# A two-round masked-product and Mamba-2 kernel: base scalars for all rows at once, the D term on TensorE, C zero-padded, the state product moved, the polynomial as one scan

**Trace summary.** One profiled execution on the slowest core, in us unless ns is written; L12 is line 12 of the kernel. 1 busy time (PEld: TensorE's weight loads), 2 busy tenths in 40 slices (PEclk: granted clock), 3 DMA queues, 4 the chain that ended last, 5 costly groups with the idle time before them and its releaser, 6 DMA issues.

```text
span 969.2 us, 22060 instructions
## 1 busy us (share of the span) xinstructions
PE 867.0 (89%) x6586; PEld 770.7 (80%) x6586; DVE 773.7 (80%) x2094; ACT 604.3 (62%) x1058; POOL 642.0 (66%) x1365
## 2 busy tenths in 40 slices
PE   3978999989989999559899898999999989899976
PEld 2668999989989999549788787878787878787744
DVE  7468999979989996576989787887777779798772
ACT  6576788868778885336665555565555656566531
POOL 4460666646665667886778787878786777777842
PEclk9779999999999999859999999999998999999955
DMA  6366787968778676001111111111111111110000
GB/s 193 114 204 231 240 281 211 316 211 266 264 217 284 199 266 202 1 23 59 56 38 55 47 45 44 46 54 35 37 49 35 51 38 55 35 36 12 4 6 9
DMA packets 97403, 110.74 MB, mean 114 GB/s; under 512 B 6320, under 2 KB 89136, under 8 KB 97328
## 3 DMA queue, kind: packets, MB, share of 16 engines
q1 hardware_dynamic: 97328, 109.75, 35.5%
HBM read 90.85 MB, written 18.87 MB: 113 GB/s over the span
## 4 chain that ended last, share of the span: by engine, by line
POOL 46%; PE 17%; issue 15%; DVE 9%; ACT 6%; DMA 5%; POOLq 1%; DVEq 0%; ACTq 0%; SPq 0%
POOL featw L522 5%; PE accA L1277 4%; DMA adj_in<-in_adj_dram 4%; PE accC L1287 4%; ACT edges L997 3%; POOL adj_in L557 3%; POOL f_rows L559 3%; PE ps L1217 2%; POOL adj_in L561 2%; POOL featw L520 2%; POOL featw L525 2%; POOL ywork L563 2%; POOL adj_in L526 2%; POOL f_rows L570 2%; DVE code L661 2%
## 5 line engine op out<-in xcount | busy, mean ns | idle before, releaser
L1277 PE MATMUL accA<-Y,maskA 128*128 128x260 f32 (+1 forms) x2048 | 318.0, 299 | 31.4 <-DVE Y L640 18.1
L1277 PEld LDWEIGHTS accA<-Y,maskA 128*128 128x128 f32 x2048 | 270.8, 196 | 49.8 <-ACT maskA L1044 21.2
L1044 ACT ACTIVATE maskA<-code 128x1024 fp32r<-128x1024 int8 x256 | 268.7, 1052 | 58.4 <-PE accC L1287 30.0
L1287 PE MATMUL accC<-Y,maskC 128*128 128x260 f32 (+1 forms) x2048 | 298.3, 290 | 1.4 <-DVE maskC L669 1.4
L1287 PEld LDWEIGHTS accC<-Y,maskC 128*128 128x128 f32 x2048 | 271.3, 195 | 2.0 <-DVE maskC L669 2.0
L669 DVE TENSOR_SCALAR maskC<-code 128x1024 fp32r<-128x1024 int8 x256 | 215.2, 845 | 0.3 <-issue 0.3
L661 DVE SCALAR_TENSOR_TENSOR code<-f_rows,neg_f,ps 128x512 int8<-128x512 f32 x256 | 178.5, 740 | 40.1 <-PE ps L1217 38.6
L997 ACT ACTIVATE edges<-adj_in 128x1024 bf16<-128x1024 f32 x128 | 133.1, 1045 | 22.9 <-DMA adj_in<-in_adj_dram 14.8
L878 DVE SCALAR_TENSOR_TENSOR code<-adj_in,f_rows,code 128x128 f32<-128x128 f32 x288 | 95.1, 352 | 0.0
L1217 PE MATMUL ps<-ident,edges 128*128 128x128 bf16 x1024 | 83.0, 226 | 12.0 <-ACT edges L997 9.0
L1217 PEld LDWEIGHTS ps<-ident,edges 128*128 128x128 bf16 x1024 | 61.3, 101 | 22.6 <-DVE code L661 7.2
(11 more groups left out here) (201 smaller groups left out, 1623.1 us busy)
## 6 DMA issues: line engine op xcount, KB each, us to landing
adj_in<-in_adj_dram SPq DMA_DIRECT2D x128, 512.0 KB, 4.5
edge_codes<-code SPq DMA_DIRECT2D x8, 2048.0 KB, 9.8
code<-edge_codes SPq DMA_DIRECT2D x32, 512.0 KB, 3.2
xn<-in_x_dram SPq DMA_DIRECT2D x4, 512.0 KB, 5.6
adj_in<-in_x_dram SPq DMA_DIRECT2D x32, 64.0 KB, 1.7
adj_in<-in_L_gnn_h_dram SPq DMA_DIRECT2D x32, 64.0 KB, 1.9
out_dram<-adj_in SPq DMA_DIRECT2D x32, 64.0 KB, 1.6
f_rows<-in_L_ffn_W_in_dram SPq DMA_DIRECT2D x1, 192.0 KB, 6.5
```

Source lines behind the costliest of these rows:

```text
L1044: s.activation(maskA[:, b % MASKS], src, ACT.Relu, bias=-2.0).then_inc(S["maskA_ready"], 1)
L1277: t_.matmul(accA[k][:, 0:2 * cols], maskA[:, b % MASKS, l * P:(l + 1) * P], Y[:, jt, 0, :, 0:cols], start=jt == 0, stop=jt == NT - 1)
L1287: m = t_.matmul(accC[k][:, 0:2 * cols], maskC[:, b % MASKS, l * P:(l + 1) * P], Y[:, jt, 1, :, 0:cols], start=jt == 0, stop=jt == NT - 1)
```

**Starting point.**

- time before, median of 3 runs: 964.98 us (961.36 to 967.29)
- profiled execution: its own time, its span: 970.91 us, 969.2 us
- busy share of the span: PE, DVE, POOL, ACT: 89%, 80%, 66%, 62%
- busy in 620 to 754 us (134 us, inside round two): PE, DVE, POOL, ACT: 125.36, 106.68, 99.97, 79.03 us
- granted TensorE clock: 620 to 754, 754 to 900, 900 to 969 us: 0.96, 1.00, 0.68
- chain that ended last, share of the span: POOL 46%, PE 17%, issue 15%, DVE 9%
- POOL L561 (xh * D) and DVE L913 (its addition), mean of one in 620 to 754 us: 779 and 411 ns
- POOL L522 (one of base_of's additions): mean of the 32, mean in 620 to 754 us: 1398, 1850 ns
- four PE matmuls of 128x128 f32 (L1443) at 690.86 us, the next weight load begins: 691.30 us

**Reference program.**

```python
x = x + gnn(layernorm(x), h0, a, temp, adj)        # x, h0 [4096, 128], adj [4096, 4096]
x = x + ffn(layernorm(x))

# gnn: U = softmax(where(adj > 0, leaky_relu(f1 + f2.T), -9e15)); two products with U
prop_u = U @ x
rowsum = sum(U * 0.5 * U, axis=1)
feat = c2 * (prop_u - x * rowsum) + (1 - c2) * (x + prop_u - x * rowsum)    # then soft threshold
pu = U @ feat
odd = c0 * (feat - c3 * pu) + (1 - c0) * h0
out = c1 * (pu + (feat - c3 * pu) * rowsum) + (1 - c1) * odd

# ffn: a Mamba-2 block, chunks of 128 rows, 4 heads of 64, state 64
z, xBC, dt = split(x @ W_in)                       # 256, 384, 4
xh, B, C = split(silu(causal_conv4(xBC)))          # 256, 64, 64
dt = softplus(dt + dt_bias)
Y_diag = (C @ B.T * exp(segsum(dt * A))) @ (xh * dt)      # by head, within a chunk
Y_off = exp(A_cum) * (C @ state)                          # the state carried over chunks
Y = (Y_diag + Y_off + xh * D) * silu(z)
out = rmsnorm(Y) * norm_w @ W_out @ W_lin + b_lin
```

**Patch.**

1. The scalars of base_of (from r, zn and rho of a row) are computed for all 32 row tiles in six wide operations at the end of round one, in place in row_out; in each slot base_of, and VectorE's x1, read their column.
2. D: instead of a product xh * D on POOL and an addition on VectorE, a diagonal matrix (the identity scaled by D) is made once, and TensorE adds xbc times it into the accumulation of the heads in PSUM, two matmuls more per slot. POOL's L561 and VectorE's L913 go.
3. C: VectorE writes the C half of xbc into a zero-padded tile cT of 128 partitions with one more operation, which replaces a matmul (L1419) and a copy on ScalarE (L1190). The products with C and with the state then run on 128 partitions instead of 64, and the matmul that builds the state contribution has 128 output rows instead of 64.
4. That matmul (L1396) now stands behind block 1 on TensorE, with a semaphore of its own (p_s), as does its wait for out_done.
5. The polynomial of the logarithm (L942 to L950, five small VectorE operations) is one tensor_tensor_scan over 24 elements and one product.

```diff
...
@@ -184,7 +184,7 @@
         ztan = y_space.take(DI)
-        cT = adj_space.take(P)
+        cT = rows_space.take(2, P)
         gate = rows_space.take(2, DI)
@@ -192,7 +192,7 @@
         xdtd = rows_space.take(DI)
-        xD = adj_space.take(DI)
+        skip_w = adj_space.take(KB, P)
         yg = rows_space.take(DI)
@@ -201,6 +201,7 @@
         tiny = rows_space.take(16, 8)
+        horner = rows_space.take(3, NH, 6)
...
@@ -327,8 +337,12 @@
             sp.dma_start(normw, norm_w.rearrange("(k p) -> p k", p=P), allow_slow_non_contiguous=True).then_inc(S["w_in"], 16)
-            for dst, src, n in ((b_row, b_lin, P), (dt_b, dt_bias, NH), (a_row, A_log, NH), (d_row, D, NH)):
+            for dst, src, n in ((b_row, b_lin, P), (dt_b, dt_bias, NH), (a_row, A_log, NH)):
                 sp.dma_start(dst, src.rearrange("(o c) -> o c", o=1).broadcast_to([P, n])).then_inc(S["w_in"], 16)
+            heads_of = D.rearrange("(k h) -> h k", h=P // HD)
+            for h in range(P // HD):
+                sp.dma_start(d_col[h * HD:(h + 1) * HD], heads_of[h:h + 1].broadcast_to([HD, KB]),
+                             allow_slow_non_contiguous=True).then_inc(S["w_in"], 16)
@@ -368,6 +382,11 @@
                 pool.wait_ge(S["pch"], chain[0])
+
+            def step_to(ins):
+
+                chain[0] += 1
+                ins.then_inc(S["pch"], 1)
@@ -487,6 +506,18 @@
+            def over_rows(i, j):
+                return coef[:, i:j].broadcast_to([P, NT])
+
+            r_all, zn_all, rho_all, kap_all = (row_out[:, :, i] for i in range(4))
+            link(g.tensor_tensor(kap_all, rho_all, over_rows(1, 2), ALU.mult))
+            link(g.tensor_tensor(kap_all, kap_all, over_rows(8, 9), ALU.add))
+            link(g.tensor_tensor(rho_all, kap_all, over_rows(10, 11), ALU.mult))
+            link(g.tensor_tensor(rho_all, rho_all, over_rows(1, 2), ALU.add))
+            link(g.tensor_tensor(r_all, r_all, rho_all, ALU.mult))
+            link(g.tensor_tensor(zn_all, r_all, zn_all, ALU.mult))
+            end_chain()
+
@@ -496,31 +527,24 @@
             pool.wait_ge(S["maskC_ready"], R1)
-            g.memset(state[0:DS, 0], 0.0)
+            g.memset(state[:], 0.0)
+            g.memset(cT, 0.0)
+            g.memset(horner[:, 0], 0.0)
+            for i in range(6):
+                g.memset(horner[:, 1, :, i], log_c[5 - i])
             g.memset(hist[:, 0, :, 0:TAPS - 1], 0.0).then_inc(S["halo_done"], 1)
                 row = g.snap(s_) if not isinstance(s_, int) else s_
-                kap, w, wz = small[:, 12:13], small[:, 14 + k % 2:15 + k % 2], small[:, 13:14]
+                kap, wz = (row_out[:, bass.ds(row, 1), i:i + 1].rearrange("p a b -> p (a b)") for i in (3, 1))
                 wait(pool, f"rowx_in{k % 2}", (s_ - k % 2) * 16 + 32)
-                link(g.tensor_copy(small[:, 8:12], row_out[:, bass.ds(row, 1), :].rearrange("p a b -> p (a b)")))
-                r, zn, rho = (small[:, i:i + 1] for i in (8, 9, 10))
-
-                link(g.tensor_tensor(kap, coef[:, 1:2], rho, ALU.mult))
-                link(g.tensor_tensor(kap, kap, coef[:, 8:9], ALU.add))
-                link(g.tensor_tensor(wz, kap, coef[:, 10:11], ALU.mult))
-                link(g.tensor_tensor(wz, wz, coef[:, 1:2], ALU.add))
-
-                wait(pool, "x1_done", s_ - 1)
-                link(g.tensor_tensor(w, wz, r, ALU.mult))
-                link(g.tensor_tensor(wz, w, zn, ALU.mult))
-                link(g.tensor_tensor(featw[:, 0], xn[:, bass.ds(row, 1), :].rearrange("p a b -> p (a b)"),
-                                     kap.broadcast_to([P, F]), ALU.mult))
+                step_to(g.tensor_tensor(featw[:, 0], xn[:, bass.ds(row, 1), :].rearrange("p a b -> p (a b)"), kap.broadcast_to([P, F]), ALU.mult))
                 link(g.tensor_tensor(featw[:, 1], h0_in[:, k % 2], coef[:, 9:10].broadcast_to([P, F]), ALU.mult))
+                wait(pool, "x1_done", s_ - 1)
                 pool.wait_ge(S["colmean_done"], 2)
@@ -552,13 +576,11 @@
                     wait(pool, "xl_ready", s_ - 2)
-                    wait(pool, "p_y", s_ - 3)
+                    wait(pool, "p_s", s_ - 3)
                     dtc = tiny[:, 2 + kc, 0:NH]
                     g.tensor_tensor(heads(xdtd, HD), heads(xdt, HD), expD[:, :, P - 1:P].broadcast_to([P, NH, HD]), ALU.mult).then_inc(S["xdt_ready"], 1)
-                    wait(pool, "y_read", s_ - 3)
-                    g.tensor_tensor(heads(xD, HD), heads(xl[:, 0:DI], HD), d_row.unsqueeze(2).broadcast_to([P, NH, HD]), ALU.mult).then_inc(S["xD_ready"], 1)
                     wait(pool, "st_done", s_ - 3)
...
@@ -778,10 +800,13 @@
-            dve.wait_ge(S["w_in"], 16 * 12)
+            dve.wait_ge(S["w_in"], 16 * 13)
             v.tensor_scalar(w_zdt[:, 0:DI], w_zdt[:, 0:DI], 0.5, None, ALU.mult)
             v.tensor_scalar(conv_bt, conv_bt, 0.5, None, ALU.mult).then_inc(S["w_ready"], 1)
+            dve.wait_ge(S["signed"], NG * BLOCKS)
+            for kb in range(KB):
+                v.tensor_scalar(skip_w[:, kb], ident[:], d_col[:, kb:kb + 1], None, ALU.mult).then_inc(S["skip_ready"], 1)
             y_second(2)
@@ -792,14 +817,6 @@
-
-            def series(z):
-                root = np.sqrt(z)
-                return np.where(z > 1e-8, 2 * np.arctanh(root) / np.maximum(root, 1e-9), 2 + 2 * z / 3)
-
-            top = 1.0 / 9.0
-            points = top / 2 * (1 - np.cos(np.pi * (np.arange(64) + 0.5) / 64))
-            log_c = [float(c) for c in np.polynomial.Polynomial.fit(points, series(points), 5, domain=[0, top]).convert().coef]
@@ -847,7 +864,7 @@
                     wait(dve, "x1b_done", T - 1)
-                    v.scalar_tensor_tensor(out=x1[:, kt], in0=part[:, 0], scalar=small[:, 14 + kt:15 + kt], in1=base[:, kt],
+                    v.scalar_tensor_tensor(out=x1[:, kt], in0=part[:, 0], scalar=row_out[:, bass.ds(row, 1), 0:1].rearrange("p a b -> p (a b)"), in1=base[:, kt],
                                            op0=ALU.mult, op1=ALU.add).then_inc(S["x1_done"], 1)
@@ -900,17 +917,11 @@
                         dve.wait_ge(S["p_y"], s_ - 3)
-                        dve.wait_ge(S["xD_ready"], s_ - 3)
                         dve.wait_ge(S["ps_ready"], s_ - 3)
                                                            tiny[:, 4 + k2, 0:NH].unsqueeze(2).broadcast_to([P, NH, HD]), ALU.mult))
+                        dve.wait_ge(S["p_s"], s_ - 3)
                         v.tensor_tensor(state[0:DS, 1 - k2], pstate[0:DS], ps[1][0:DS, 0:DI], ALU.add).then_inc(S["st_done"], 1)
-
-                def y_skip():
-
-                    if ok[3]:
-                        dve.wait_ge(S["vch"], summed_y[0])
-                        summed_y[0] = step(v.tensor_tensor(ysum, ysum, xD, ALU.add))
@@ -923,7 +934,7 @@
-                    e, two, si, z, p = (tiny[:, i, 0:NH] for i in (10, 11, 12, 13, 14))
+                    e, two, si, p = (tiny[:, i, 0:NH] for i in (10, 11, 12, 14))
                     for i in range(1, 4):
@@ -936,21 +947,17 @@
                     dve.wait_ge(S["vch"], last)
-                    last = step(v.tensor_tensor(z, si, si, ALU.mult))
+                    last = step(v.tensor_tensor(horner[:, 0, :, 1:6], si.unsqueeze(2).broadcast_to([P, NH, 5]),
+                                                si.unsqueeze(2).broadcast_to([P, NH, 5]), ALU.mult))
                     conv_step(7)
                     dve.wait_ge(S["vch"], last)
-                    last = step(v.tensor_scalar(p, z, log_c[-1], None, ALU.mult))
+                    last = step(v.tensor_tensor_scan(horner[:, 2].rearrange("p h c -> p (h c)"), horner[:, 0].rearrange("p h c -> p (h c)"),
+                                                     horner[:, 1].rearrange("p h c -> p (h c)"), 0.0, ALU.mult, ALU.add))
                     conv_step(8)
-                    others = [None, None, normalise2, y_state, y_skip]
-                    for cf, other in zip(log_c[-2:0:-1] + [None], others):
-                        dve.wait_ge(S["vch"], last)
-                        if cf is None:
-                            last = step(v.scalar_tensor_tensor(out=p, in0=p, scalar=log_c[0], in1=si, op0=ALU.add, op1=ALU.mult))
-                        else:
-                            last = step(v.scalar_tensor_tensor(out=p, in0=p, scalar=cf, in1=z, op0=ALU.add, op1=ALU.mult))
-                        if other is not None:
-                            other()
-
+                    dve.wait_ge(S["vch"], last)
+                    last = step(v.tensor_tensor(p, horner[:, 2, :, 5], si, ALU.mult))
+                    normalise2()
+                    y_state()
                     wait(dve, "xdt_ready", s_ - 3)
@@ -961,7 +968,6 @@
                     y_state()
-                    y_skip()
                     y_within()
@@ -975,7 +981,10 @@
                     dve.wait_ge(S["ctan_ready"], s_ - 1)
```

(59 more changed lines are left out.)

**After the run.** Change in run time: -6.4%.

The changed kernel takes 903.23 us (median of 4 runs, 899.35 to 907.59) against 966.13 us for the kernel before, run beside it: a ratio of 0.936, with a 95% interval of 0.930 to 0.942. The direction was right, the size was not: 63 us instead of 25 us.

What follows compares the result with a forecast made beforehand. The prediction took GpSimd's chain to bound round two, with TensorE close behind and pacing it after the change. 965 us, less 21 for 30 slots, less 4 for the last stages, plus 1.5: about 941 us, 924 to 957 in 8 of 10 cases.

Steps and rivals of the forecast that it cites:

- The loop through GpSimd set the slot, and the change frees it: Round two: waits run through GpSimd (POOL) from slot to slot; it sheds about 3 of 16 us per slot, gaining slack.
- 0.94 us of waits on TensorE: Round two: TensorE's waits ahead of head products and state product, 13.0 + 17.2 us over 32 slots, go.
- TensorE then sets the pace: Round two: with slack on GpSimd, TensorE limits; a slot falls from about 15.9 to about 15.2 us.
- Net plus 0.2 us: TensorE per slot: gains four diagonal passes for D, loses two passes for C; net 0.2 us more work.
- the missing C product: TensorE per slot: the two passes for C go, saving about 0.35 us with their wait.
- The diagonal products as a cost: TensorE per slot: four 128x128 matmul passes for D are added; such passes took 0.44 to 0.55 us before.
- VectorE isn't the new limit, because it had been waiting for GpSimd: Round two: VectorE loses a 0.41 us addition and four tiny operations, gains a 0.2 us copy; it waited for L570.
- The last stages: Last five stages without masks: missing C copy, shorter polynomial and missing addition save nearly 1 us each, 4 us in all.
- The strongest way to the other side: Round two: TensorE already limits; added work costs 0.3 us a slot, perhaps lower clock; about 974 us (slower by over 1%: 0.04).

**Why the prediction was wrong in size.**

The kernel went from 966 to 903 us, 63 us faster, where 25 us were forecast. The measured outcome has two main causes of about equal size. GpSimd's loop, which set the pace of round two, became shorter: the base scalars made for all rows at once, alone in the kernel before, gave 31 us (934.3 us). And TensorE's own stream of matmuls, which stood right behind that loop, became shorter too, because the C path with its 64-wide tiles went: taking only the C part back out of the changed kernel cost 40 us (942.8 us). A slot, the work for one row tile, went from 15.66 to 13.68 us; 1.09 us of it came with the wide scalars alone and 0.89 us with the rest.

Point by point:

- **The loop through GpSimd set the slot, and the change frees it.** Right. With the scalars of the base made for all rows at once and nothing else changed, a slot fell from 15.66 to 14.57 us. The forecast expected 0.94 us of waits on TensorE to go; the slot lost 1.09 us. (It took the slot before as 15.9 us; the mean is 15.66 us.)
- **TensorE then sets the pace.** Half right. With the wide scalars alone TensorE is busy 392.79 of 400 us, but it still waits in each slot for VectorE ahead of the C product (4.7 us in 16 slots), and the chain of waits still runs mainly through GpSimd and VectorE. The changed kernel has TensorE at 395.92 and VectorE at 392.05 of 400 us: two engines are close to their limit together. TensorE alone sets the pace only in the kernels with the C part or the tile shapes taken back, where it is busy 398.62 and 398.28 of 400 us and the chain is nearly all its instructions.
- **"Net plus 0.2 us" for TensorE.** This is the step that failed, and in it the price of the C path. The forecast set the diagonal products (0.44 to 0.55 us) against the missing C product (0.35 us) and expected a slot of 15.2 us. Measured is 13.68 us, 0.89 us less than with the wide scalars alone, and this although the diagonal products are in it. Taking back the C part costs 1.18 us a slot, where 0.35 us had been counted. Of these, 0.66 us are the tile shapes alone: with the C and state products on 64 partitions and the state contribution with 64 output rows, all else as in the changed kernel, the time was 929.3 us. The remaining 0.52 us are the product that turned C: in the slot looked at, 0.36 us from its start to the next, as forecast, and 0.21 us by which the row of eight before it lengthens. ScalarE's copy shows no price. The cost of the shapes is at the seams: each passage from a full 128x128 tile to a 64x128 or 128x64 one or back delayed the next weight load by 0.14 to 0.30 us, six times a slot with the shapes taken back, 1.27 us in all from start to start. About half of it came back elsewhere: 0.44 us as a wait for VectorE ahead of the diagonal products, which the changed kernel has and the one with small tiles doesn't (1.22 against 0.78 us between the starts), and 0.21 us because two loads behind a full tile begin later than behind a small one (1.06 against 0.95 us and 0.32 against 0.22 us). The forecast took its prices from the length of the products, and a seam stands in no product's length; in the trace it is the distance between two starts of weight loads, or a small "issue" behind it. The Trainium skill says in "TensorEngine Tiling (Array Packing)", section Key Properties: "Mode switching requires drain". The traces here agree in that each such passage is delayed; that the array drains in it they don't show.
- **The diagonal products as a cost.** The price was right: from start to start the four passes take 0.45 us (1.34 us with them, 0.89 us in the kernel with xh * D back on GpSimd and VectorE, both with a full tile behind). Their use was missed. That kernel took 921.9 us, 18.7 us more: VectorE, at 98.6% busy, set the pace.
- **VectorE isn't the new limit, because it had been waiting for GpSimd.** Wrong for the shorter slot. Besides, its work in a slot isn't a fixed amount: with the wide scalars alone and the same instructions its busy time for a slot rose from 12.7 to 14.2 us, and from the kernel with the scalars taken back to the changed kernel from 12.4 to 13.4 us. The cause stays open.
- **Sum for a slot.** 14.57 us with the wide scalars alone, plus 0.45 us for the diagonal products, less 1.18 us for the C part, is 13.84 us against the measured 13.68 us. The 0.16 us left are of the size of the wait for VectorE ahead of the C product. It is gone in the changed kernel with the C part undone and stays when only the state product is moved, so one of the parts that spare VectorE work, the D part or the scan, may have taken it away. The scan wasn't tested by itself.
- **The state product moved behind block 1.** The forecast gave it no term, and none is seen: moved alone, the kernel took 963.9 us, 0.998 of the kernel before (0.996 to 1.000). The wait that stood ahead of it was a symptom of GpSimd's loop and turned up ahead of the head products.
- **The last stages.** 4 us were forecast; the two spans differ by 6.4 us behind the last transpose. The granted clock differs too: 0.50 before and 0.76 after. With the tile shapes taken back the stretch is 38.2 us at 0.59 and with the D part taken back 36.0 us at 0.59, against 32.8 us at 0.76 and 39.2 us at 0.50, so the shorter latencies that were forecast and the clock aren't told apart here.
- **The strongest way to the other side** was more work on TensorE and a lower granted clock. The clock from 460 to 860 us was 0.98 before and 1.00 after.

The parts don't add up, since three engines are close to each other: taken back one at a time out of the changed kernel, the scalars cost 21 us, the C part 40 us and the D part 19 us, 80 us in all for a change worth 63 us. The changed kernel was timed in the first group of runs only; the kernel before, timed beside every group, had medians of 964.1 to 966.1 us, so such a difference can be off by some 2 us for that reason.

**What to carry to other kernels.**

When one engine's loop is shortened, look at which engine stands right behind it. Here it was TensorE's stream, which had to be re-priced with the change in it, from start to start of its instructions and not from their lengths, and compared only between stretches that end at the same kind of tile. A zero-padded operand that keeps every tile of TensorE at 128x128 can be worth more than the work it adds (here 26 us of 929 us). Before an engine's idle time is counted as room, look at whether it is another engine's leg of the same loop: of 4.5 us on GpSimd 2.3 us were.

**What the runs showed of the hardware.**

A matmul on 64 partitions wasn't cheaper than the same one on 128: the C product with the state has a median of 480 ns in the 64\*128 tile and of 435 ns in the 128\*128 tile, in two kernels that differ in nothing but the shapes of three products. But behind a full tile the next weight load begins earlier, 0.33 us after the start of this product's loads instead of 0.63 us. The Trainium skill, "TensorEngine Tiling (Array Packing)", section When to Use Tiling, recommends row tiling for a contraction of 64 or less; here nothing ran beside the lone 64-wide tile, no gain is seen, and the three products in small tiles cost 0.66 us of a slot of 14.34 us.
